# The last two tiles one after the other: output products per tile, root on ScalarE, reciprocal on VectorE

## The diff under test

The last unit, the pair of tiles 0 and 1, becomes two units of one tile each. TensorE does all four output products of tile 0, then all four of tile 1, with one semaphore count for each product. For these two units the variance plus epsilon and root are one activation on ScalarE (`zroot`) and the reciprocal is a VectorE instruction (`zrec`), in place of GpSimd's two instructions. Each tile has its own addition, statistics, normalization and store. Epsilon, as an operand of the activation, is a new constant, written by GpSimd at the start. The other units stay as they are.

```diff
-UNITS = ((0, 0, CT), (1, 0, CT), (2, 0, CT), (3, 0, CT // 2), (3, CT // 2, CT))
+UNITS = ((0, 0, CT), (1, 0, CT), (2, 0, CT), (3, 0, 1), (3, CT // 2, CT), (3, 1, 2))
+TOLD = {3: (0, 3), 4: (1, 3), 5: (0, 7)}
...
 PE_ORDER
-    downt 1 1; hidh 1 3 @1; downt 1 2; hidh 0 1 @7; downt 1 3; hidh 0 2 @3; hidh 0 3 @6; downt 0 0 @25; downt 0
-    1-3
+    downt 1 1; hidh 1 3 @1; downt 1 2; hidh 0 1 @7; downt 1 3; hidh 0 2 @3; hidh 0 3 @6; downt 0 0 @25;
+    downt 0 1-7
...
 DVE_ORDER
-    zbn 2; nrm1 2; zres 4; zbn 4; nrm1 4; zres 3; zbn 3; nrm1 3
+    zbn 2; nrm1 2; zres 4; zbn 4; nrm1 4; zres 3; zbn 3; zres 5; zbn 5; zrec 3;
+    nrm1 3; zrec 5; nrm1 5
...
 ACT_ORDER
-    3; hi 2 2 3; acth 0 0; acth 1 0; z 2; acth 1 1-3; acth 0 1-3
+    3; hi 2 2 3; acth 0 0; acth 1 0; z 2; acth 1 1-3; acth 0 1-3; zroot 3;
+    zroot 5
...
 POOL_ORDER
-    lop 0 2 3; zrs 1; lop 0 3 1; lop 0 3 3; zrs 2; zrs 4; zrs 3
+    lop 0 2 3; zrs 1; lop 0 3 1; lop 0 3 3; zrs 2; zrs 4
...
+            g.memset(eps[:], EPS).then_inc(const_ready, 1)
...
+                elif s[0] == "zroot":
+                    u = s[1]
+                    c, lo, hi = UNITS[u]
+                    act.wait_ge(mv1_ready, zbn_tiles(u))
+                    if nth[s] == 1:
+                        act.wait_ge(const_ready, 6)
+                    nc.scalar.activation(rstd[:, 1, c, 0, lo:hi], mv[:, 1, c, lo:hi, 1], ACT.Sqrt, bias=eps[:, 0:1])\
+                        .then_inc(root_ready, 1)
...
-                    full(dve, ("downt", u - LAST, KB - 1))
+                    half, part = TOLD[u]
+                    full(dve, ("downt", half, part))
...
+                elif s[0] == "zrec":
+                    u = s[1]
+                    c, lo, hi = UNITS[u]
+                    dve.wait_ge(root_ready, nth["zroot", u])
+                    v.reciprocal(rstd[:, 1, c, 1, lo:hi], rstd[:, 1, c, 0, lo:hi]).then_inc(rec_ready, 1)
...
-                    dve.wait_ge(rstd1_ready, nth["zrs", u])
+                    if ("zrec", u) in nth:
+                        dve.wait_ge(rec_ready, nth["zrec", u])
+                    else:
+                        dve.wait_ge(rstd1_ready, nth["zrs", u])
...
-                    _, half, k = s
-                    if k == 0:
+                    _, half, part = s
+                    tile, k = divmod(part, KB)
+                    if part == 0:
...
-                    for i in range(CT // 2):
+                    for i in range(CT // 2) if half else (tile,):
```

More of the change, by code:

```diff
@@ L173, in build @@
         w = sb("w", [P, NW])
+        eps = sb("eps", [P, 1])
         idft = sb("idft", [P, 2, P])
@@ L181, in build @@
         wflag = sb("wflag", [1, SEGS + 1])
+        root_ready, rec_ready = sem("root_ready"), sem("rec_ready")
         early = ctx.enter_context(ExitStack())
@@ L326, in zres_no @@
             order = [s[1] for s in dve_steps if s[0] == "zres"]
-            return sum(CT // 2 if UNITS[v][0] == LAST else 1 for v in order[:order.index(u) + 1])
+            return sum(UNITS[v][2] - UNITS[v][1] if UNITS[v][0] == LAST else 1 for v in order[:order.index(u) + 1])
         def zbn_tiles(u):
@@ L387, in _ @@
             g.memset(lags[:, 0:P - 1], 0.0).then_inc(const_ready, 1)
-            pool.wait_ge(const_ready, 4)
+            g.memset(eps[:], EPS).then_inc(const_ready, 1)
+            pool.wait_ge(const_ready, 5)
             g.affine_select(out=ident[:], in_=ident[:], compare_op=ALU.not_equal, fill=1.0, base=0,
@@ L681, in _ @@
                     _, lo, hi = UNITS[u]
-                    full(dve, ("downt", u - LAST, KB - 1))
+                    half, part = TOLD[u]
+                    full(dve, ("downt", half, part))
                     for b in range(lo, hi):
                         t = tiles(LAST)[:, b, :]
-                        v.tensor_tensor(t, psum[:, bank["downt", u - LAST, 0][b - lo], 0:P], t, ALU.add)\
+                        v.tensor_tensor(t, psum[:, bank["downt", half, 0][b - half * CT // 2], 0:P], t, ALU.add)\
                             .then_inc(zres_ready, 1)
@@ L756, in into @@
                     elif old[0] == "downt":
-                        pe.wait_ge(zres_ready, zres_no(LAST + i[0]))
+                        pe.wait_ge(zres_ready, zres_no((5, 4)[i[0]]))
                 return psum[:, bank[s][which], :]
@@ L819, in attention @@
                     pe.wait_ge(y_ready, upto("ys", c))
-                    pe.wait_ge(const_ready, 5)
+                    pe.wait_ge(const_ready, 6)
                     out = into(s)
```

## The computation

```python
def _layernorm(x, axis=-1, eps=1e-05):
    m = jnp.mean(x, axis=axis, keepdims=True)
    v = jnp.var(x, axis=axis, keepdims=True)
    return (x - m) / jnp.sqrt(v + eps)
...
    def _L0_ffn_ref(x, w1_w, w1_s, w2_w, w2_s, h1_w, h1_s, h2_w, h2_s, w3_w, w3_s):
...
        h = jax.nn.silu(_tlin(x, w1_w, w1_s)) * _tlin(x, w2_w, w2_s)
        h = jax.nn.gelu(_tlin(h, h1_w, h1_s), approximate=False)
        h = jax.nn.gelu(_tlin(h, h2_w, h2_s), approximate=False)
        return _tlin(h, w3_w, w3_s)
...
    x = _layernorm(x + _L0_attn_ref(x, ...), axis=-1)
    x = _layernorm(x + _L0_ffn_ref(x, ...), axis=-1)
```

## The kernel as it stood

| | us |
|---|---|
| time, median of 3 runs (lowest to highest) | 174.49 (174.11 to 174.54) |
| the profiled execution's own time / its span | 174.78 / 173.0 |
| PE busy in the span | 164.5 (95%) |
| DVE / ACT / POOL busy | 124.5 (72%) / 99.4 (57%) / 79.9 (46%) |
| one DVE addition / statistics / aggregation / normalization of a tile, last stage | 0.283 / 0.283 / 0.163 / 0.343 |
| POOL, last pair: variance plus epsilon / power | 0.23 / 0.71 |
| ACT, one activation on 128x4 numbers | 0.20 |
| ACT_TABLE_LOAD, each of 8 | 1.283 |

### Profiler output for the unedited kernel

How to read it: one execution, slowest core, us unless ns; L and a number is a source line. 1 busy time by engine, 2 the same in 40 slices (tenths; PEclk the granted TensorE clock), 3 DMA queues, 4 the chain that set the end, 5 groups by cost and what they waited for, 6 DMA issues and landing times.

```text
span 173.0 us, 2540 instructions
## 1 busy us (share of the span) xinstructions
PE 164.5 (95%) x792; PEld 132.0 (76%) x792; DVE 124.5 (72%) x257; ACT 99.4 (57%) x163; POOL 79.9 (46%) x89
## 2 busy tenths in 40 slices
PE   7999998999999999999999999999999999999950
PEld 2777666757988885888889888888888888899950
DVE  0449999999999997993437989581499974342641
ACT  2260798001125319636479975858999987773310
POOL 2008699999998994970202432213018610000231
PEclk9999999999999999999999999999999999999995
DMA  5969993020000000000000000100000100000021
GB/s 130 313 247 419 325 317 102 0 54 11 0 0 4 0 0 0 2 0 4 0 0 2 0 4 0 54 7 0 4 0 2 63 0 0 0 0 4 4 94 34
DMA packets 8127, 9.51 MB, mean 55 GB/s; under 512 B 880, under 2 KB 6064, under 8 KB 8112
## 3 DMA queue, kind: packets, MB, share of 16 engines
q1 hardware_dynamic: 7824, 9.06, 16.0%
q10 hardware_dynamic: 288, 0.25, 0.6%
HBM read 8.23 MB, written 1.07 MB: 54 GB/s over the span
## 4 chain that ended last, share of the span: by engine, by line
PE 69%; POOL 13%; DVE 5%; issue 5%; DMA 3%; ACT 2%; POOLq 1%; DVEq 0%; ACTq 0%
PE psum L855 44%; PE psum L815 9%; PE psum L814 6%; POOL kv0a L433 5%; POOL xs_b L421 4%; POOL xs_a L421 3%; DMA wx<-in_first 3%; PE psum L891 2%; PE psum L831 2%; DVE prod_a L611 1%; DVE xs_a L611 1%; DVE tok L596 1%; PE psum L800 1%; PE psum L780 1%; PE psum L899 1%
## 5 line engine op out<-in xcount | busy, mean ns | idle before, releaser
L855 PE MATMUL psum<-hidden,wr 128*128 128x512 f32 (+1 forms) x312 | 67.6, 372 | 0.0
L855 PEld LDWEIGHTS psum<-hidden,wr 128*128 128x128 f32 x312 | 54.2, 189 | 9.7
L670 DVE TENSOR_TENSOR hidden<-ring,hidden 128x512 fp32r<-128x512 f32 x36 | 27.0, 764 | 23.3 <-ACT hidden L558 23.3
L538 ACT ACTIVATE ring<-psum,scales 128x512 f32<-128x512 f32 x44 | 29.8, 688 | 18.7 <-PE psum L855 18.3
L558 ACT ACTIVATE hidden<-ring 128x512 fp32r<-128x512 f32 x44 | 26.7, 630 | 2.7 <-DVE ring L664 2.2
L433 POOL TENSOR_TENSOR kv<-tok,k 128x512 f32<-128x512 f32 x16 | 16.8, 1077 | 19.1 <-PE psum L815 16.7
L630 DVE TENSOR_REDUCE y<-qy 128x64 f32<-128x512 f32 x32 | 20.7, 672 | 0.1
L621 DVE TENSOR_TENSOR qy<-psum,tok 128x512 f32<-128x512 f32 x32 | 20.8, 676 | 0.0
L439 POOL TENSOR_TENSOR hidden<-ring,hidden 128x512 fp32r<-128x512 f32 x8 | 11.9, 1488 | 18.7 <-ACT hidden L558 18.7
L399 POOL TENSOR_SCALAR rstd<-mv 128x4 f32<-128x4 f32 (+1 forms) x9 | 2.5, 278 | 36.3 <-DVE mv L703 29.9
L815 PE MATMUL psum<-kv,toep 128*128 128x256 f32 x64 | 19.0, 379 | 0.0
(11 more groups left out here) (92 smaller groups left out, 236.9 us busy)
## 6 DMA issues: line engine op xcount, KB each, us to landing
w<-in_w SPq DMA_DIRECT2D x4, 704.0 KB, 9.3
toep<-lags_out SPq DMA_DIRECT2D x8, 256.0 KB, 5.4
tok<-in_x SPq DMA_DIRECT2D x4, 256.0 KB, 3.7
wx<-in_xT SPq DMA_DIRECT2D x3, 256.0 KB, 6.1
out_x<-tok SPq DMA_DIRECT2D x3, 256.0 KB, 2.0
spec<-in_spec SPq DMA_DIRECT2D x1, 385.0 KB, 4.9
wx<-in_first SPq DMA_DIRECT2D x1, 320.0 KB, 4.4
out_x<-tok SPq DMA_DIRECT2D x2, 128.0 KB, 2.8
```

What stands on the lines that cost most here:

```text
L538: nc.scalar.activation(ring_of(b), src, func, scale=scale).then_inc(act_ready, 1)
L670: v.tensor_tensor(t[:, 1, b[2], :], ring_of(b), t[:, 0, b[2], :].bitcast(F32), ALU.subtract)\
L855: ins = nc.tensor.matmul(out, wt, xt, start=(i == 0), stop=(i == len(todo) - 1))
```

## Forecast, written ahead of the run

The prediction took the kernel's end as a chain waiting for the last tile pair, not a throughput. Last normalization at 168.8 instead of 169.83 gains 1.0 us, tail unchanged at 3.2: 173.5 us forecast, range 172.9 to 174.2.

## On the chip

Faster: a run takes 0.87% less time than it did.

The changed kernel takes 173.06 us (median of 6 runs, 172.69 to 173.30) beside 174.33 us (174.11 to 174.54) for the kernel before in the same comparison: 1.27 us less by the medians, and a ratio of 0.9913 with a 95% interval of 0.9888 to 0.9937 (the medians alone would give 0.9927). Executions that took over 1.5% longer than the fastest of the same kernel are left out of every ratio. The profiled execution took 173.30 us with a span of 171.5, against 173.0 before. Both profiled executions lie above their kernel's median (173.30 against 173.06, 174.78 against 174.33), so the difference of the spans, 1.5 us, is larger than that of the medians.

What follows compares the result with a forecast made beforehand.

Steps and rivals of the forecast that it cites:

- the shorter chain: Last products to last normalization: the last normalization ends at about 168.8 instead of 169.83, a gain of 1.0 us.
- I take the tail as unchanged, 3.2 us: Kernel's end, after the last normalization: two 64 KB stores replace one of 128 KB, tail still 3.2 us.
- The strongest way to the slower side: Last stores: 64 KB lands another 0.8 us later, the second queues 0.8 us; end about 175.1; slower overall 0.07.
- The table load: ScalarE, before the first root: 1.28 us load runs ahead of the wait, ending at 166.84; behind it, about 0.5 lost.
- The first tile's products: TensorE's last output products: eight per tile at 0.122 us each, the first tile done at about 165.9.
- The second tile's addition: VectorE, last tile: starts at about 166.9, after the first tile's addition and statistics (0.8 us); takes 0.28.
- its root: ScalarE, second tile: about 0.2 us plus a handover of 0.1 after aggregation at 167.7, giving 168.0.
- What was left behind the root: VectorE, from 168.0: first tile's reciprocal and normalization precede the second reciprocal; last normalization ends at about 168.8.

## Afterwards

### Why the prediction was right in direction and too small

**The main cause of the gain** is the shorter chain from TensorE's last products to the last normalization: it takes 3.90 us instead of 4.97, 1.07 less; that was forecast at 1.0 and held. TensorE's program holds its second half twice, and the second branch never runs on these inputs. With that branch taken out of both kernels, which removes what disturbs their last stores, the changed kernel is still 1.26 us ahead by the medians (172.29 against 173.55). In the profiles of these two, what lies behind the start of the last products is shorter by 1.21 us: 1.08 in the chain and 0.13 in the tail behind it. Their spans differ by 0.9 only, because the last products of the changed one start 0.31 us later. Kernels with the same work ahead of that point started them anywhere from 164.7 to 165.1 us; why, no run shows.

**The parts of that chain.** With the products alternating between the tiles again the chain is 4.23 us, so the order is worth 0.33 of it. With GpSimd's root it is 4.37 (165.02 to 169.39), so the new root is worth 0.47. The rest, about 0.27 if the parts simply add, is left for the single-tile units; no run isolates it. In the time itself the root's part doesn't show: with GpSimd's root the kernel took 0.9921 of the kernel before, as good as the change's 0.9913, with its last stores further apart and its tail, from the last normalization to the end, shorter by 0.54 us in the profile.

**The step that failed: "I take the tail as unchanged, 3.2 us".** From the last normalization to the end the profile shows 2.55 us instead of 3.17. The prediction's tail of 3.17 held a disturbance. A 16 KB instruction packet took some 1.4 us just ahead of the last store's data, and the store's last packets came one at a time from 171.4, when it has ended, until 172.1. Without TensorE's second branch that packet is gone, the same 128 KB store lands in 1.7 us instead of 2.7, the tail is 2.09 and the whole kernel takes 0.9936 of its time. In the changed kernel the packet goes only at 171.2, after the stores; others ahead of it still delay the end, through the store before the last two and the issue of the first small store, and without the branch its tail falls to 1.96. Without the branch the two tails differ by 0.13 us, so in these profiles about 0.5 of the 0.62 is a collision that moved, not work that the change removed. How much of the measured time that is, the runs leave open: between 1.27 us with the branch and 1.26 without it the medians show nothing, while the ratios (0.9913, and 0.9868 / 0.9936 = 0.9932) leave 0.2%, within their intervals.

In both kernels two of the three late packets, 0.02 MB each on the instruction queue, are gone with the branch; how the branch brought them about, no run shows. Beside such a packet the last store of the kernel before landed 1.0 us later (2.7 us instead of 1.7), after TensorE's work was done.

**The strongest way to the slower side was wrong in its mechanism.** It read 2.8 us at 128 KB against 2.0 at 256 KB as a price of small stores. Undisturbed, 64 KB land in 1.6 us, 128 KB in 1.7 and 256 KB in 2.0 (the changed kernel without the branch); both 128 KB stores behind the 2.8 had an instruction packet beside them (at 166.6 and 170.1 us), and the same 256 KB store took from 2.0 to 4.3 us in the traces. With both last tiles in one store the changed kernel took 0.9912 of the kernel before. With only the last store of the kernel before cut in two that took 1.0034, again with an instruction packet ahead of the two. The size was not the cause; two rows with medians of three and two stores could not carry that reading.

**The table load** was read rightly: it ran from 165.75 to 167.03, ahead of the wait, and ScalarE then stood idle for 0.23 us more.

**One term was off, and luck made up for it.** The first tile's products were forecast to end at about 165.9, but its addition started only at 166.40, because VectorE was still normalizing the earlier pair (165.88 to 166.48) and the products waited for the last activation (it ends at 165.72, the seventh product starts at 165.78, and the sixteen take 2.11 us instead of 1.95). The second tile's addition then stood behind VectorE's own work in the chain that the trace gives (TensorE's products end at 167.16, the first tile's aggregation at 167.23), and its root ended at 168.36 instead of 168.0: 0.17 us late once the 0.19 by which the stage started later is taken off. What was left behind the root took 0.59 us instead of 0.8, so that the last normalization, forecast at 168.8, ended at 168.95. The two errors cancelled: that the chain came out at 3.90 us against the 3.94 forecast is in part luck.

**Why the order of products mattered so much.** With alternating products the time was 0.9996 of the kernel before: the order alone undid the whole gain, 0.33 us of it in the chain and 1.33 in the tail. In the profile of that run the first of the three late instruction packets goes at 164.6 us and the third at 170.2, within the last stores; with the tiles in turn they go at 166.0 and 171.2. Why the order moves these packets no run shows, and the kernel with alternating products was not run without the branch.

### What to carry to other kernels

Before the tail of a kernel is taken as fixed, look at all DMA queues in the last microseconds, the instruction queue too: a store that lands 1 us late beside an instruction packet is a cost that can be removed (here by dropping a branch that never runs on these inputs, 0.9936 of the time; the kernel then no longer serves the inputs that need it). When an end chain is shortened, work from its start to the last result and from there to the end as two sums, since what one gains the other may take back. A median of two or three transfers says little about size: in these runs 128 KB stores took 1.7 to 3.7 us to land.

### What the runs showed of the hardware that was not expected

- One 16 KB instruction packet took 0.9 to 2.0 us (share of 16 engines times the window), and most stores that were under way beside one landed in 2.1 to 4.3 us instead of 1.6 to 2.0.
- SP's issue of a 64 KB store took 0.90 us in one trace, while the store ahead was held up (3.7 us to landing), and 0.33 to 0.43 in all others, even behind a store that needed 3.4 us.
- GpSimd's power on one number per partition took 0.56 to 0.58 us, against 0.71 for two and 1.04 for four; ScalarE's square root took 0.29 and VectorE's reciprocal 0.13 to 0.16.
- Twenty-four more TensorE instructions at the start of the program came with four of six executions as before and two about 1.6 us longer; whether they are the reason is not shown.
